# Moving the quantisation of the feed-forward weights from the preparation to the expert stage

## The diff under test

The maxima of the weight rows and the scales move to VectorE in the expert stage (the first four maxima before its first tile, four in the first chunk, the scales at its fifth expert). GpSimd then scales, clips and converts the 14 row tiles, between the split of its weights and the masks of the third chunk; before, ScalarE and VectorE did it. TensorE transposes the integers in six groups in chunks 2 to 4, and ScalarE copies them. In the preparation the side work of VectorE is cut in halves, at most one piece a step; the slots begin at step 3 in place of 6; fillers are 5 or 2 in place of 4 or 2; x no longer waits for the feed-forward weights to land; projections have two buffers. A few operations behind the inverse are merged. The loops of routing, experts, normalisation and feed-forward, written with a loop instruction before, are written out.

```diff
+        def step_after(kind, n):
+            size = 1 if kind == "modulation" or (kind, n) == ("fold", 0) else TILES
+            return (slot_of[kind, n] + size - 1 + FIRST_SLOT) // 2
+        wanted = [(step_after("project", c) + 3, "low", c, h) for c in range(CHUNKS) for h in range(2)]
+        later = [(step_after("fold", i) + 2, "fold_low", i, h) for i in range(3) for h in range(2 if i else 1)]
+        later += [(step_after("modulation", 0) + 1 + 2 * h, "modulation", i, h) for i in range(KT) for h in range(2)]
+        later += [(3 + i, "constants", i, 0) for i in range(3)]
+        piece_at = {}
+        for first, kind, n, part in wanted + sorted(later):
+            while first in piece_at:
+                first += 1
+            piece_at[first] = (kind, n, part)
+        assert max(piece_at) < R // 2
...
-                        sp.wait_ge(ld_ffn, 16 * 7)
...
+                    need(act, proj_low, 2 * (c - 1))
...
-                shift(range(0, 6))
-                project(3)
-                shift(range(6, 2 * MT))
-                project(4)
-                shift(range(2 * MT, 2 * MT + KT))
+                for c in range(3, CHUNKS):
+                    project(c)
...
-                    occupy(nc, w, bank[6], 4 if j < FIRST_SLOT else 2)
+                    occupy(nc, w, bank[6], 2 if FIRST_SLOT <= j < FIRST_SLOT + LAST_SLOT else 5)
+                pe.wait_ge(row_used, R // 2 + 1)
+                nc.tensor.transpose(bank[0][0:R, 0:R], elim[:, R:2 * R], ident[0:R, 0:R]).then_inc(m_turned, 1)
                 pe.wait_ge(m_copied, 1)
...
-                def low(c):
+                def low(c, h):
                     v.wait_ge(proj_high, c + 1)
-                    part = w["hid"][R:P, c * CH:(c + 1) * CH]
-                    nc.vector.tensor_tensor(part, proj[R:P, :], part.bitcast(F32), ALU.subtract).then_inc(proj_low, 1)
-                def fold_low(i):
+                    half = slice(h * CH // 2, (h + 1) * CH // 2)
+                    part = w["hid"][R:P, c * CH:(c + 1) * CH][:, half]
+                    nc.vector.tensor_tensor(part, proj[R:P, c % 2, half], part.bitcast(F32), ALU.subtract).then_inc(proj_low, 1)
...
-                    side(j - FIRST_SLOT)
-                    side(j - FIRST_SLOT + 1)
+                    side(j // 2)
...
-                me.link(nc.vector.tensor_tensor(scratch[:, :], elim[:, 0:R], ident[0:R, 0:R], ALU.mult))
-                nc.vector.tensor_reduce(col[:, 3:4], scratch[:, :], AX_X, ALU.add).then_inc(chol_done, 1)
-                nc.vector.sem_inc(m_copied, 1)
+                nc.vector.scalar_tensor_tensor(scratch[:, :], elim[:, 0:R], 1.0, ident[0:R, 0:R], ALU.mult, ALU.mult,
+                                               accum_out=col[:, 3:4]).then_inc(chol_done, 1)
...
+                me.link(nc.vector.scalar_tensor_tensor(scratch[:, :], bank[1][0:R, 0:R], 1.0, raw_t[:, :], ALU.mult, ALU.mult,
+                                                       accum_out=col[:, 7:8]))
                 me.link(nc.vector.tensor_scalar(col[:, 7:8], col[:, 7:8], 0.0, 2.0, ALU.is_ge, ALU.mult))
-                me.link(nc.vector.tensor_scalar(col[:, 7:8], col[:, 7:8], -1.0, None, ALU.add))
-                me.link(nc.vector.tensor_scalar(q_t[:, 1, :], q_t[:, 0, :], col[:, 7:8], None, ALU.mult))
-                nc.vector.tensor_copy(q_t[:, 0, :], q_t[:, 1, :]).then_inc(q_signed, 1)
+                me.link(nc.vector.tensor_scalar(col[:, 7:8], col[:, 7:8], -1.0, col[:, 5:6], ALU.add, ALU.mult))
+                nc.vector.tensor_scalar(q_t[:, :, :], bcast_mid(bank[1][0:R, 0:R], 2), col[:, 7:8], None,
+                                        ALU.mult).then_inc(q_signed, 1)
...
+        GROUP = 6
+        TURN_STEPS = {(2, 0): 0, (2, 5): 1, (3, 0): 2, (3, 5): 3, (4, 0): 4, (4, 5): 5}
+        LARGEST_STEPS = {(0, 0): 4, (0, 1): 5, (0, 2): 6, (0, 3): 7}
...
-            with engine.Fori(2, CHUNKS - 1) as c:
+            for c in range(2, CHUNKS - 1):
...
+                def turn(i):
+                    if i == 0:
+                        pe.wait_ge(ints_ready, ROWS)
+                    need(pe, turned_used, i)
+                    out = gate_bank[1][:, :].bitcast(BF16)
+                    for b in range(GROUP):
+                        last = nc.tensor.transpose(out[:, b * P:(b + 1) * P], ints[:, GROUP * i + b, :], w["ident_b"][:, :])
+                    last.then_inc(ints_turned, 1)
                 def body(c, first, more):
                     for n in range(NE):
                         second_layer(c, n)
+                        if (c, n) in TURN_STEPS:
+                            turn(TURN_STEPS[c, n])
...
+                def largest(i):
+                    out, rows = ((w["absmax"][:, 2 * i:2 * i + 2], rows_gu[:, 2 * i:2 * i + 2, :]) if i < MT
+                                 else (w["absmax"][:, MT + i:MT + i + 1], rows_d[:, i - MT, :]))
+                    me.add(nc.vector.tensor_reduce(out, rows, AX_X, ALU.max, apply_absolute_value=True))
+                def row_scales():
+                    me.wait()
+                    me.link(nc.vector.tensor_scalar(w["row_scale"][:, :], w["absmax"][:, :], 1.0 / QMAX, None, ALU.mult))
+                    nc.vector.reciprocal(w["absmax"][:, :], w["row_scale"][:, :]).then_inc(steps_ready, 1)
...
                 def body(c, first, more):
+                    if c == 1:
+                        masks()
+                    if c == 3:
+                        v.wait_ge(ints_ready, ROWS)
                     for n in range(NE):
+                        if (c, n) in LARGEST_STEPS:
+                            largest(LARGEST_STEPS[c, n])
+                        if (c, n) == (0, 4):
+                            row_scales()
                         if n in BANK_STEPS and BANK_STEPS.index(n) in V_BANKS and not first:
...
+                for i in range(4):
+                    largest(i)
...
-                with pool.Fori(2, CHUNKS) as c:
+                def quantise(i):
+                    if i == 0:
+                        pool.wait_ge(steps_ready, 1)
+                    rows = rows_gu[:, i, :] if i < 2 * MT else rows_d[:, i - 2 * MT, :]
+                    nc.gpsimd.tensor_scalar(rows, rows, w["absmax"][:, i:i + 1], MAGIC, ALU.mult, ALU.add).then_inc(scaled, 1)
+                    pool.wait_ge(scaled, i + 1)
+                    nc.gpsimd.tensor_scalar(rows, rows, MAGIC + QMAX, MAGIC - QMAX - 1, ALU.min, ALU.max).then_inc(clipped, 1)
+                    pool.wait_ge(clipped, i + 1)
+                    if i < 2 * MT:
+                        out = ints[:, 0:KT * 2 * MT, :].rearrange("p (f m) n -> p f m n", f=KT)[:, :, i, :]
+                        nc.gpsimd.tensor_scalar(out, rows.rearrange("p (f n) -> p f n", f=KT), -MAGIC, 1.0,
+                                                ALU.add, ALU.mult).then_inc(ints_ready, 1)
+                    else:
+                        out = ints[:, KT * 2 * MT:, :].rearrange("p (j k) n -> p j k n", k=KT)[:, :, i - 2 * MT, :]
+                        nc.gpsimd.tensor_scalar(out[:, 0:MT - 1, :], rows[:, 0:(MT - 1) * P].rearrange("p (j n) -> p j n", n=P),
+                                                -MAGIC, 1.0, ALU.add, ALU.mult)
+                        nc.gpsimd.tensor_scalar(out[:, MT - 1, 0:TAIL], rows[:, (MT - 1) * P:], -MAGIC, 1.0,
+                                                ALU.add, ALU.mult).then_inc(ints_ready, 1)
+                for i in range(ROWS):
+                    quantise(i)
+                for c in range(2, CHUNKS):
                     masks(c)
```

More of the change, by code:

```diff
@@ L114, in prepare @@
         ob_t = s.sb("ob_t", [P, KT, 2, R])
-        proj = s.sb("proj", [P, CH])
+        proj = s.sb("proj", [P, 2, CH])
         b2_pad = s.sb("b2_pad", [P, D])
@@ L120, in prepare @@
         rms_w = s.sb("rms_w", [P, KT])
-        mask8 = s.sb("mask8", [P, SEQ], U8)
-        maskf = s.sb("maskf", [P, SEQ])
-        count = s.sb("count", [P, 2])
         select = s.sb("select", [P, NE])
[L127 to L145, removed]
+        big = w["big"]
+        rows_gu, rows_d, ints = w["rows_gu"], w["rows_d"], w["ints"]
+        w1 = big[:, 2 * KT * TOK:2 * KT * TOK + KT * NE * P].rearrange("p (k n) -> p k n", k=KT)
+        at = KT * TOK
+        w["qkv_raw"] = qkv_raw = big[:, at:at + 3 * KT * D].rearrange("p (i k n) -> p i k n", i=3, k=KT)
+        at += 3 * KT * D
+        rw = big[:, at:at + KT * P].rearrange("p (k n) -> p k n", k=KT)
+        w["w2_raw"] = w2_raw = big[:, 0:NE * D].rearrange("p (n d) -> p n d", n=NE)
         ld_chol, ld_const, ld_proj, ld_fold = s.sem("ld_chol"), s.sem("ld_const"), s.sem("ld_proj"), s.sem("ld_fold")
@@ L157, in prepare @@
         silu_ready, mod_ready = s.sem("silu_ready"), s.sem("mod_ready")
-        inv_ready, shifted, clipped, ints_ready, turned, turned_used = (
-            s.sem(n) for n in ("inv_ready", "shifted", "clipped", "ints_ready", "turned", "turned_used"))
```

(165 more changed lines are left out.)

6 lines of the change are left out of this document (removed).

## The computation

```python
# layer 0: low-rank conditioning, then a mixture of experts (8 experts, top 2)
mtr = orthogonalise(mode_to_rank)            # Cholesky of a 64x64 Gram matrix, its inverse
proj = einsum('bsd,kd->bsk', x, input_basis) * spectral[:, None, :]
hidden = einsum('bsk,kr->bsr', proj, mtr) * rank[:, None, :]
y = einsum('bsr,ro->bso', hidden, output_basis)
w = softmax(y @ router_w + router_b); top-2 weights, renormalised
h1 = gelu(einsum('btd,nde->btne', y, W1) + b1)
x = x + sum_n w_n * (h1_n @ W2_n + b2_n)
# layer 1: attention (16 heads), projection, RMS norm with modulation, then
def weight_quant(w):                         # one scale a row
    scale = max(abs(w), axis=1) / 127
    return clip(round(w / scale), -128, 127) * scale
def act_quant(x, c):                         # one scale for all of x
    scale = sigmoid(c) * max(abs(x)) / 127
    return clip(round(x / scale), -128, 127) * scale
xq = act_quant(xn, clip_x)
h = act_quant(silu(xq @ weight_quant(w_gate).T) * (xq @ weight_quant(w_up).T), clip_down)
x = x + h @ weight_quant(w_down).T
```

## The kernel as it stood

| | us |
|---|---|
| median of 3 runs (lowest, highest) | 581.56 (578.76, 583.01) |
| profiled execution, its span | 582.71, 580.9 |
| busy PE, VectorE (DVE), ScalarE (ACT), GpSimd (POOL) | 512.1, 425.1, 359.6, 163.3 |

### Profiler output for the unedited kernel

How to read it: one execution, slowest core, us unless ns; L and a number is a source line. 1 busy time by engine, 2 the same in 40 slices (tenths; PEclk the granted TensorE clock), 3 DMA queues, 4 the chain that set the end, 5 groups by cost and what they waited for, 6 DMA issues and landing times. The chain is left out here.

```text
span 580.9 us, 12912 instructions
## 1 busy us (share of the span) xinstructions
PE 512.1 (88%) x4494; PEld 353.8 (61%) x4494; DVE 425.1 (73%) x1004; ACT 359.6 (62%) x677; POOL 163.3 (28%) x206
## 2 busy tenths in 40 slices
PE   8988868879999999999998679999999754899797
PEld 3555634457878888788886547777777542333332
DVE  4897877756676675766666279888898468599977
ACT  0255984536664646546453157888888781999594
POOL 2000000080100000000000157777776246456500
PEclk9799777969999999999999869999999979899989
DMA  7760000002322322223220000000000000000025
GB/s 194 245 262 2 1 1 0 1 1 92 93 91 75 100 81 91 84 81 91 79 65 0 2 1 4 3 3 3 4 2 4 3 0 0 2 1 0 0 82 209
DMA packets 16547, 29.83 MB, mean 51 GB/s; under 512 B 4696, under 2 KB 4984, under 8 KB 16240
## 3 DMA queue, kind: packets, MB, share of 16 engines
q1 hardware_dynamic: 13312, 25.56, 13.7%
q10 hardware_dynamic: 3056, 3.56, 2.0%
q0 software_dynamic: 128, 0.03, 0.0%
HBM read 24.84 MB, written 4.31 MB: 50 GB/s over the span
## 5 line engine op out<-in xcount | busy, mean ns | idle before, releaser
L906 ACT ACTIVATE moe_high<-moe_act_h 128x512 fp32r<-128x512 f32 x64 | 40.4, 632 | 66.1 <-DVE moe_act_h L980 59.9
L1252 POOL TENSOR_TENSOR att_probs<-att_probs,att_inv 128x512 f32<-128x512 f32 x64 | 67.6, 1087 | 34.0 <-DVE att_inv L1215 34.0
L963 DVE TENSOR_TENSOR moe_low<-moe_act_h,moe_high 128x512 fp32r<-128x512 f32 x64 | 46.6, 729 | 31.5 <-ACT moe_high L906 30.9
L1033 POOL COPY mask_pad<-gate_high 128x32 f32 (+1 forms) x16 | 6.8, 452 | 221.7 <-POOLq L601 113.3
L832 PE MATMUL moe_bank<-moe_high,w_high 128*128 128x512 f32 x128 | 51.7, 404 | 2.8 <-DVE moe_low L963 2.8
L980 DVE TENSOR_TENSOR moe_act_h<-moe_act_h,big 128x512 f32<-128x512 f32 x56 | 38.6, 689 | 17.9 <-ACT moe_act_h L917 17.9
L917 ACT ACTIVATE moe_act_h<-moe_bank,b 128x512 f32<-128x512 f32 x64 | 43.5, 680 | 12.9 <-PE moe_bank L803 12.8
L832 PE MATMUL moe_bank<-moe_high,w_low 128*128 128x512 f32 x128 | 51.3, 401 | 0.0
L832 PE MATMUL moe_bank<-moe_low,w_high 128*128 128x512 f32 x128 | 50.8, 397 | 0.0
L1284 ACT ACTIVATE att_probs_t<-att_bank 128x512 f32<-128x512 f32 x64 | 37.6, 612 | 21.1 <-PE att_bank L1143 21.1
L1552 PE MATMUL ffi_bank<-ffi_xq,gu_t 128*128 128x512 bf16 (+1 forms) x192 | 46.2, 387 | 3.6 <-DVE big L1577 3.3
(11 more groups left out here) (249 smaller groups left out, 1249.4 us busy)
## 6 DMA issues: line engine op xcount, KB each, us to landing
big<-gate_dram SPq DMA_DIRECT2D x56, 256.0 KB, 3.1
x_all<-in_x SPq DMA_DIRECT2D x8, 512.0 KB, 7.6
out<-ffo_y SPq DMA_DIRECT2D x8, 512.0 KB, 2.6
big<-in_w ACTq DMA_DIRECT2D x1, 1024.0 KB, 8.3
big<-in_w SPq DMA_DIRECT2D x1, 1024.0 KB, 9.9
big<-in_down ACTq DMA_DIRECT2D x1, 704.0 KB, 7.0
big<-in_gate ACTq DMA_DIRECT2D x1, 640.0 KB, 5.0
big<-in_up ACTq DMA_DIRECT2D x1, 640.0 KB, 6.0
```

Of the source, the lines that this page charges most:

```text
L906: nc.scalar.activation(high[:, n % 2, :], act_h[:, n % 2, :], ACT.Copy).then_inc(high_ready, 1)
L963: nc.vector.tensor_tensor(low[:, n % 2, :], act_h[:, n % 2, :], high[:, n % 2, :].bitcast(F32), ALU.subtract).then_inc(low_ready, 1)
L1252: nc.gpsimd.tensor_tensor(part, part, bcast_last(inv[:, g, :], SEQ), ALU.mult).then_inc(norm_ready, 1)
```

## Forecast, written ahead of the run

Two places were to decide: the VectorE-TensorE chain of the inverse, and the expert stage, where TensorE is busy throughout and waits for GpSimd. 581.6 - 18 + 22 = 585 us, leaned to 584; range 573 to 592.

## On the chip

Change in run time: +2.8%.

The changed kernel takes 597.98 us (median of 4 executions, 597.47 to 600.74) against 582.21 us for the kernel before, measured again (4 executions; 581.37 us over the 13 that the variants below are compared with): ratio 1.0277, 95% interval 1.024 to 1.0315. It is slower by 2.8%. The profiled spans are 595.7 and 580.9 us.

The account below looks back on a forecast made before the run.

Parts of the forecast that it names:

- this standstill: Expert stage: TensorE waits about 17 us for the third chunk's masks, which stand behind GpSimd's quantising.
- the written-out loops: Loops written out instead of using a loop instruction: at most 3 us saved, later stages being mostly held by engines.
- The passes: GpSimd's quantising in the expert stage: 36 at 0.43 us and 6 at 0.89, some 24 us with waits.
- The lower clock behind the standstill: Expert stage: TensorE runs at a lower clock after its wait for the masks, costing about 2 us.
- the transposes of the integers: Expert stage: 36 TensorE transposes of quantised feed-forward weights, at most 0.36 us per four, estimated at 3 us.
- the saving in the inverse: Preparation: the 32 steps of the matrix inverse shrink from 2.53 to 2.05 to 2.1 us each, about 14 us.
- 18 us saved: Inverse about 14 us, merged operations behind it 1 us, written-out loops at most 3 us.
- 22 lost: Expert stage: about 17 us of TensorE waiting, 3 us of transposes, about 2 us at lower clock; none hidden.
- leaning down by one: Total time: lowered from 585 to 584 us, as the clock should stay up in a denser inverse.
- A change within 1%: Whole kernel: outcome given chance 0.44, against 0.24 for faster and 0.32 for slower by over 1%.

## Review

### Why the prediction was wrong in its size

The changed kernel is 2.8% slower because TensorE stands for 18.6 us in the expert stage. It goes through its program in order, and at the first expert of the second chunk it wants the gate masks of the third; GpSimd copies these only behind its quantising of the feed-forward weights, which lasts until 155.3 us, while TensorE comes at 137.4 us. With this copy put ahead of the quantising, and nothing else changed, the kernel took 578.4 us instead of 598.0, and was 0.8% faster than before the change (ratio 0.9917, 0.988 to 0.9954). The forecast, 584 us, had this standstill and was 14 us too low. Half of that lies in savings that it expected from the inverse and the written-out loops and that didn't come.

- **The standstill was forecast, rightly and nearly in size.** The argument was that the scales come late, that 42 passes of GpSimd follow, and that the masks stand behind them: 17 us of standstill, 18.6 measured. The passes were put at 0.43 and 0.89 us; they took 0.40 to 0.48 and 0.77 to 0.85 us where nothing interfered, and up to 1.53 us while VectorE was busy, 26.4 us in all instead of 24.
- **The rest of the expert stage was near.** From the last operation of routing to the masks' place the first chunk took 30.5 us instead of 28.9. About 1.0 us of these 1.6 lies before the first gated tile, where TensorE's matmuls already came 0.43 us apart instead of 0.235, at the lower clock; the row maxima didn't hold that tile up, as VectorE was done with its four and waited 2.02 us for TensorE. The lower clock behind the standstill costs about 2.5 us (ten matmuls 0.43 us apart instead of 0.235, and four mask transposes of 0.77 us instead of 0.36; 2 us forecast), the transposes of the integers cost 2.0 us (3 forecast). With the 18.6 this is 24.7 of the 25.7 us by which the stage grew; 22 had been forecast. The later first chunk had been left out.
- **The failed step is the saving in the inverse.** The matrix inverse is a chain of 32 steps in which VectorE and TensorE take turns. All of them were taken to shrink to 2.05 to 2.1 us, 14 us in all; the measured saving is 7.5 us (81.0 to 73.5). The bare step came out as read (2.04 us), but three things were not in the sum. The small side jobs that prepare constants moved one step ahead, to step 3, and VectorE waited 4.0 us there for a transfer. The clock fell behind that wait, and the next three steps took 8.4 us instead of 6.1; in the kernel before they had taken 8.4 us as well, without such a wait, so this is a saving that didn't come. And a piece of 0.42 us doesn't fit the gap entirely: 16 such steps take 2.16 us, some 2 us in all. With the constants' jobs put together at step 6 and nothing else changed, the inverse took 69.2 us instead of 73.5, and with the masks ahead as well 68.3 us, both at full clock. The forecast had not asked whether the inputs of the earlier jobs were there. The transfer in question is issued at 9.3 us and used at 17.2 us; in the kernel before, where x still waited for the weights to land, it was issued at 8.9 us and there by 16.1 us. The transfers ran at 351 GB/s from 10 to 20 us instead of 311. How much the busier transfers and how much the earlier step did was not separated.
- **The written-out loops gave almost nothing.** At most 3 us had been taken for them. From the beginning of attention to the end, a part in which little but the loops differs, the profiled executions took 249.5 and 248.9 us, and the variants with the same code there 248.9 to 251.6. Routing gained 1.3 us, in a stretch where the granted clock also rose (0.92 before, 1.00 after), so that the loops' share there can't be told; no run isolated them.
- **The sum.** Forecast: 18 us saved, 22 lost, 584 us after leaning down by one. By the profiled executions 10.9 us were saved and 25.7 lost, a difference of 14.8 us in the span. With the saving as measured and the loss as forecast the sum would have been 581.6 - 10.9 + 22, some 593 us, just above the range (573 to 592). Of the 14 us between 584 and 598, 7.1 come from the savings, above all the inverse, 3.7 from the expert stage, 1.6 from leaning down (the terms add to 585.6), and the rest is the difference between profiled executions and medians. The lean was for a clock that "should stay up in a denser inverse". Over the whole inverse it did (0.95 instead of 0.87), but with a dip to 0.60 from 17.5 to 26 us, and the 2.05 us a step had been read at full clock already, so that nothing more was to come from it. A change within 1% was held the likeliest; it was 2.8%.

### What to carry to other kernels

When work moves to an engine that seems idle, look at what stands behind it in that engine's program, and when the engine that needs it arrives: GpSimd had been idle for most of the expert stage, and the 26 us put there blocked a copy of 0.8 us. Put the short job with a consumer first; that single exchange was worth 19.6 us here. When a side job is moved forward, the transfers that it needs have to be earlier too: here one job moved by one step, and a chain of 2 us steps stood for 4 us.

### What the runs showed of the hardware

With all maxima and scales put ahead of the first tile, a VectorE multiplication of 14 columns took 5.38 us beside GpSimd's splits, which read two operands in SBUF, and 0.17 us in the changed kernel, with GpSimd idle. It ended within 0.03 us of the last split of an unbroken row of them. With the masks copied ahead of the quantising and the constants' jobs at step 6, a VectorE subtraction of 512 columns with both inputs in SBUF took 6.43 us beside the same row of splits, where it takes 0.69 us undisturbed, and ended 0.55 us after the last split. The row maxima of VectorE, which have one input, were not slowed (eight in 5.24 us; one takes 0.68 or 0.88 us in the changed kernel with GpSimd idle). By the Trainium skill, SBUF — State Buffer, section SBUF: two separate sides, VectorE (in a two-port mode or with two SBUF inputs) and GpSimd share a pair of ports which whichever starts first holds for its whole instruction. The trace agrees that one blocks the other, but 5.38 and 6.43 us are longer than any one of GpSimd's instructions in those rows (at most 1.25 us): here VectorE didn't get its turn between them. It does at other times: in the changed kernel the same subtraction took 1.20 and 1.77 us beside a row of splits as unbroken. What decides is open.

In the inverse, a pause of 3.8 us of TensorE was followed by a granted clock of 0.76 from 20 to 30 us; with the constants' jobs moved, and so without the pause, it was 1.00 from 20 to 40 us. By the Trainium skill, TensorE: Matmul & The Clock Gate, section What's actually happening, the clock depends on how busy the engine has been. The trace agrees for the pause; but the kernel before had 0.82 from 20 to 30 us, and its TensorE had no pause above 0.63 us from 10 to 20 us, so a pause isn't needed for it.
